# Edge counts as two halves of eight nodes, and bucket ranks from sums of one-hots

## The edit

The 16 nodes of a group are taken as two halves of 8. Each half has its own first chunk (`mid`, a second entry of `starts`) and four chunks, and its one-hots have 25 x 8 = 200 columns. A group thus has eight chunk steps of 200 and 192 columns, where it had six of 400 and 384. The products write every second run of 8 columns of the same banks. Before the stage it is tested that four chunks suffice for every half.

```diff
 def pair_keys(g, q, first):
-    six = bass.ds(first, CG)
-    return v.scalar_tensor_tensor(pair_in[q % 2], minus_group[:, six], minus_base[:, bass.ds(g, 1)], pair_key[:, six],
-                                  ALU.is_equal, ALU.mult)
+    mid = v.value_load(starts[0:1, bass.ds(g + 4 * P, 1)], min_val=0, max_val=NC)
+    for at, base, half in ((first, minus_base, 0), (mid, minus_mid, 1)):
+        four = bass.ds(at, CH)
+        ins = v.scalar_tensor_tensor(pair_in[q % 2][:, half * CH:half * CH + CH], minus_group[:, four], base[:, bass.ds(g, 1)],
+                                     pair_key[:, four], ALU.is_equal, ALU.mult)
+    return ins
 def pair_hots(g, q):
-    for k in range(CG):
+    for k in range(2 * CH):
         v.tensor_scalar(pair_hot[q % 2][:, k, :], count_key[:], pair_in[q % 2][:, k:k + 1], None, ALU.is_equal)
...
 first = pe.value_load(starts[0:1, bass.ds(g, 1)], min_val=0, max_val=NC)
+mid = pe.value_load(starts[0:1, bass.ds(g + 4 * P, 1)], min_val=0, max_val=NC)
-for k in range(CG):
-    low = lo_ring[:, bass.ds((first + k) & (LO_RING - 1), 1), :].rearrange("p a f -> p (a f)")
-    pe.matmul(b0[:, 0:w0], low[:, 0:P], pair_hot[q % 2][:, k, 0:w0], start=k == 0, stop=k == CG - 1)
-    pe.matmul(b1[:, 0:GW - w0], low[:, P:2 * P], pair_hot[q % 2][:, k, 0:GW - w0], start=k == 0, stop=k == CG - 1)
+for half, at in enumerate((first, mid)):
+    cols = slice(half * HALF, (half + 1) * HALF)
+    to0 = b0[:, 0:w0].rearrange("p (h d) -> p h d", d=GN)[:, :, cols]
+    to1 = b1[:, 0:GW - w0].rearrange("p (h d) -> p h d", d=GN)[:, :, cols]
+    for k in range(CH):
+        low = lo_ring[:, bass.ds((at + k) & (LO_RING - 1), 1), :].rearrange("p a f -> p (a f)")
+        hots = pair_hot[q % 2][:, half * CH + k, :].rearrange("p (h d) -> p h d", d=HALF)
+        pe.matmul(to0, low[:, 0:P], hots, start=k == 0, stop=k == CH - 1)
+        pe.matmul(to1, low[:, P:2 * P], hots[:, 0:HI - 1, :], start=k == 0, stop=k == CH - 1)
```

```diff
-    v.tensor_tensor(bucket_hot[j % 2], ..., ALU.is_equal).then_inc(s("bucket_hot"), 1)
+    hot, two, four = bucket_hot[j % 2], bucket_sum2[j % 2], bucket_sum4[j % 2]
+    link(v.tensor_tensor(hot, ..., ALU.is_equal))
+    pairs = hot.rearrange("p (k two) b -> p k two b", two=2)
+    link(v.tensor_tensor(two, pairs[:, :, 0, :], pairs[:, :, 1, :], ALU.add))
+    pairs = two.rearrange("p (k two) b -> p k two b", two=2)
+    v.tensor_tensor(four, pairs[:, :, 0, :], pairs[:, :, 1, :], ALU.add).then_inc(s("bucket_hot"), 1)
...
-    for k in range(BLK - 1):
-        pe.matmul(at[:, (k + 1) * NBK:BLK * NBK]..., ones16[:], hot[:, k:k + 1, :].to_broadcast([P, BLK - 1 - k, NBK]), ...)
+    pe.matmul(at...[:, :, 1, :], ones16[:], hot...[:, :, 0, :], start=False, stop=False)
+    for k in range(0, BLK // 2, 2):
+        pe.matmul(at[:, (2 * k + 2) * NBK:(2 * k + 4) * NBK]..., ones16[:], two[:, k:k + 1, :].to_broadcast([P, 2, NBK]), ...)
+    pe.matmul(at[:, BLK // 2 * NBK:BLK * NBK]..., ones16[:], four[:, 0:1, :].to_broadcast([P, BLK // 2, NBK]), ...)
     pe.matmul(held_out, ident16[:], l3_held[:], start=True, stop=False)
-    for k in range(BLK):
-        ins = pe.matmul(held_out, ident16[:], hot[:, k, :], ...)
+    for k in range(BLK // 4):
+        ins = pe.matmul(held_out, ident16[:], four[:, k, :], ...)
```

More of the change, by code:

```diff
@@ L33 @@
 CG = 6
+HALF = GN // 2
+CH = 4
 A_SPLIT = 25
@@ L124, in build @@
         adjacency_block = adjacency.rearrange("(b p q) f -> p b (q f)", p=P, q=TG)
-        starts_dram = dram("starts_dram", [4 * P], i32)
+        starts_dram = dram("starts_dram", [8 * P], i32)
         ident = sb("ident", [P, P])
@@ L180, in build @@
         at += BLK * NBK
+        bucket_sum2 = [arena[:, at + q * BLK // 2 * NBK // 2:at + (q + 1) * BLK // 2 * NBK // 2].bitcast(f16).rearrange("p (k b) -> p k b", b=NBK) for q in range(2)]
+        at += BLK // 2 * NBK
+        bucket_sum4 = [arena[:, at + q * BLK // 4 * NBK // 2:at + (q + 1) * BLK // 4 * NBK // 2].bitcast(f16).rearrange("p (k b) -> p k b", b=NBK) for q in range(2)]
+        at += BLK // 4 * NBK
         lo_in = arena[:, at:at + TG * K]
@@ L237, in build @@
         twice = sb("twice", [P, D])
-        count_key = sb("count_key", [P, HI * GN], i16)
+        count_key = sb("count_key", [P, HI * HALF], i16)
         io256 = sb("io256", [P, 2 * P], f16)
@@ L241, in build @@
         is_group = sb("is_group", [P, 4])
-        minus_base = sb("minus_base", [P, NG])
+        minus_base, minus_mid = sb("minus_base", [P, NG]), sb("minus_mid", [P, NG])
         group_first, group_past = sb("group_first", [P, 4]), sb("group_past", [P, 4])
         first_chunk, last_chunk = sb("first_chunk", [P, 4]), sb("last_chunk", [P, 4])
-        first_chunk_i = sb("first_chunk_i", [P, 4], i32)
-        starts = sb("starts", [1, 4 * P], i32)
+        group_mid, mid_chunk, span = sb("group_mid", [P, 4]), sb("mid_chunk", [P, 4]), sb("span", [P, 4])
+        first_chunk_i = sb("first_chunk_i", [P, 8], i32)
         verdict = sb("verdict", [P, 4])
@@ L267, in build @@
         for q in range(2):
[L268 to L271, removed]
+            pair_hot.append(hid_T[:, at:at + 2 * CH * HI * HALF // 2].bitcast(f16).rearrange("p (c f) -> p c f", c=2 * CH))
+            at += 2 * CH * HI * HALF // 2
+            pair_in.append(hid_T[:, at:at + 2 * CH])
+            at += 2 * CH
         lo_ring = hid_T[:, at:at + LO_RING * P].bitcast(f16).rearrange("p (c f) -> p c f", c=LO_RING)
-        assert at + LO_RING * P <= NP
+        at += LO_RING * P
+        starts = hid_T[0:1, at:at + 4 * P + NG].bitcast(i32)
+        assert 3 * NCT <= at and at + 4 * P + NG <= NP
         count_bank = [(4, 5), (0, 1)]
@@ L378, in _ @@
             sp.wait_ge(s("starts_moved"), 16)
-            sp.dma_start(starts[:], starts_dram.rearrange("(a n) -> a n", a=1)).then_inc(s("starts_moved"), 16)
+            sp.dma_start(starts, starts_dram[0:4 * P + NG].rearrange("(a n) -> a n", a=1)).then_inc(s("starts_moved"), 16)
             flat_sorted = l3_sorted[FRONT:FRONT + NBK * CAP, :].rearrange("(p a) d -> p (a d)", p=P)
@@ L587, in _ @@
             ch.link(pool.memset(minus_max[:], -COUNT_MAX))
-            ch.link(pool.iota(count_key[:], pattern=[[1, HI * GN]], base=1, channel_multiplier=0, **exact))
+            ch.link(pool.iota(count_key[:], pattern=[[1, HI * HALF]], base=1, channel_multiplier=0, **exact))
             ch.link(pool.iota(io256[:], pattern=[[1, 2 * P]], base=1, channel_multiplier=0, **exact))
@@ L591, in _ @@
             ch.link(pool.iota(minus_base[:], pattern=[[-GN, NG]], base=0, channel_multiplier=0, **exact))
+            ch.link(pool.iota(minus_mid[:], pattern=[[-GN, NG]], base=-HALF, channel_multiplier=0, **exact))
             ch.link(pool.iota(group_first[:], pattern=[[GN * P, 4]], base=0, channel_multiplier=GN, **exact))
+            ch.link(pool.iota(group_mid[:], pattern=[[GN * P, 4]], base=HALF, channel_multiplier=GN, **exact))
             ch.link(pool.iota(group_past[:], pattern=[[GN * P, 4]], base=GN, channel_multiplier=GN, **exact))
@@ L1005, in _ @@
             link(v.tensor_scalar(is_group[:], group_first[:], float(N) - 0.5, None, ALU.is_lt))
-            for nodes, chunks in ((group_first, first_chunk), (group_past, last_chunk)):
+            for nodes, chunks in ((group_first, first_chunk), (group_mid, mid_chunk), (group_past, last_chunk)):
                 for t in range(4):
@@ L1010, in _ @@
                                          accum_out=chunks[:, t:t + 1]))
-            link(v.tensor_copy(first_chunk_i[:], first_chunk[:]))
+            v.tensor_copy(first_chunk_i[:, 0:4], first_chunk[:])
+            link(v.tensor_copy(first_chunk_i[:, 4:8], mid_chunk[:]))
             v.sem_inc(s("setup"), 1)
+            link(v.tensor_tensor(span[:], last_chunk[:], mid_chunk[:], ALU.subtract))
+            link(v.tensor_scalar(span[:], span[:], CH - 0.5, None, ALU.is_gt))
+            link(v.tensor_reduce(over_sum[:], span[:], axis=AX.X, op=ALU.add))
+            link(v.tensor_tensor(span[:], mid_chunk[:], first_chunk[:], ALU.subtract))
+            link(v.tensor_scalar(span[:], span[:], CH - 0.5, None, ALU.is_gt))
+            link(v.scalar_tensor_tensor(mid_chunk[:], group_first[:], -float(K) / GN, mid_chunk[:], ALU.mult, ALU.add))
+            link(v.tensor_scalar(mid_chunk[:], mid_chunk[:], K * (LAG + 1) - CH + 0.5, None, ALU.is_gt))
+            link(v.tensor_tensor(span[:], span[:], mid_chunk[:], ALU.add))
+            link(v.tensor_tensor(span[:], span[:], is_group[:], ALU.mult))
+            link(v.tensor_reduce(feature_top[:], span[:], axis=AX.X, op=ALU.add))
+            link(v.tensor_tensor(over_sum[:], over_sum[:], feature_top[:], ALU.add))
             link(v.tensor_tensor(last_chunk[:], last_chunk[:], first_chunk[:], ALU.subtract))
@@ L1023, in _ @@
             link(v.tensor_tensor(verdict[:, 2:3], verdict[:, 2:3], verdict[:, 3:4], ALU.add))
+            link(v.tensor_tensor(verdict[:, 2:3], verdict[:, 2:3], over_sum[:], ALU.add))
```

(30 more changed lines are left out.)

## What the kernel has to compute

```python
edge_index = jnp.stack([src, dst])        # 200,000 edges, sorted by dst
# layers 1 and 2 sum rows over the same edges, six times in all
h = jax.ops.segment_sum(x[src], dst, num_segments=n)
# layer 3 sums edge attributes by the source node
seg = edge_index[0]
sums = jax.ops.segment_sum(edge_attr, seg, num_segments=n)
```

## The kernel as it stood

| | |
|---|---|
| median of 3 | 4792.33 us (4792.01 to 4797.96) |
| profiled execution, its time | 4790.63 us |
| profiled execution, its span | 4788.9 us |
| TensorE products busy | 3273.0 us (68%) |
| TensorE weight loads busy | 2089.3 us (44%) |
| VectorE busy | 2520.1 us (53%) |
| ScalarE busy | 1530.6 us (32%) |
| GpSimd busy | 3178.4 us (66%) |
| chain, by engine | PE 39%, POOL 30%, issue 14%, DVE 7% |

### Its profile

The page is one execution under the profiler, slowest core; times in us unless marked ns, Lnnn a source line. Parts: engine busy times, 40 slices in busy tenths (PEclk is TensorE's granted clock), DMA queues, the critical chain, the costliest instruction groups (busy, mean ns, idle before and its releaser), DMA issues.

```text
span 4788.9 us, 94079 instructions
## 1 busy us (share of the span) xinstructions
PE 3273.0 (68%) x23495; PEld 2089.3 (44%) x23496; DVE 2520.1 (53%) x7582; ACT 1530.6 (32%) x3833; POOL 3178.4 (66%) x3156
## 2 busy tenths in 40 slices
PE   5588888888889888888464365165376265477277
PEld 2244444444444444444254254154255254356165
DVE  5487877778877877787631211411231221231498
ACT  3233333333333333333322122121222122122098
POOL 0277777777777777776277777877757777767700
PEclk8699999999999999999787687587568587669699
DMA  5444444444444444444165275175137255337376
GB/s 173 140 99 103 99 99 99 102 99 101 100 101 102 98 98 98 102 98 100 37 233 184 86 233 169 64 230 170 68 126 252 80 202 170 101 117 224 80 283 235
DMA packets 505437, 641.28 MB, mean 134 GB/s; under 512 B 323429, under 2 KB 380099, under 8 KB 499054
## 3 DMA queue, kind: packets, MB, share of 16 engines
q1 hardware_dynamic: 342845, 489.07, 32.0%
q0 software_dynamic: 101760, 110.75, 10.7%
q10 hardware_dynamic: 60720, 40.23, 2.7%
HBM read 446.94 MB, written 189.43 MB: 133 GB/s over the span
## 4 chain that ended last, share of the span: by engine, by line
PE 39%; POOL 30%; issue 14%; DVE 7%; DMA 3%; DVEq 1%; ACT 1%; SPq 0%; POOLq 0%; ACTq 0%
POOL l_sorted L659 30%; PE bank L1659 13%; PE bank L1664 9%; PE bank L1660 7%; PE bank L1690 2%; DVE hid_T L1501 1%; DMA ld_all<-l_sorted 1%; PE bank L1688 1%; PE bank L1786 1%; PE bank L1792 1%; PE bank L1852 1%; DVE hid_T L1257 1%; DVE hid_T L1236 1%; PE bank L1696 1%; DVEq L1245 1%
## 5 line engine op out<-in xcount | busy, mean ns | idle before, releaser
L659 POOL DMA_INDIRECT l_sorted<-arena,l_pos x1568 | 1647.4, 1051 | 626.8 <-issue 479.9
L644 POOL DMA_INDIRECT ld_all<-rel_table,rel_and_z x1564 | 1525.9, 976 | 726.6 <-issue 645.3
L1659 PE MATMUL bank<-hid_T 128*128 128x400 f16 x2346 | 825.9, 352 | 258.1 <-issue 128.5
L1660 PE MATMUL bank<-hid_T 128*128 128x384 f16 x2346 | 793.4, 338 | 0.0
L1257 DVE TENSOR_SCALAR hid_T<-count_key,hid_T 128x400 f16<-128x400 int16 x2346 | 625.9, 335 | 215.6 <-PE bank L1664 196.1
L1736 PE MATMUL bank<-ld_all 128*128 128x256 fp8e4 (+1 forms) x3822 | 476.9, 292 | 150.5 <-DMA ld_all<-adjacency 83.8
L1659 PEld LDWEIGHTS bank<-hid_T 128*128 x2346 | 228.8, 98 | 752.7 <-issue 748.8
L1664 PE MATMUL bank<-ld_all,arena 128*32 x4692 | 534.8, 233 | 0.1
L717 ACT CAST ld_all<-bank 128x400 fp8e4<-128x400 f32 x391 | 191.1, 489 | 1018.2 <-PE bank L1664 930.7
L1736 PEld LDWEIGHTS bank<-ld_all 128*128 128x128 f16 x3822 | 393.4, 108 | 224.1 <-issue 155.7
L1736 PE MATMUL bank<-rel_and_z,ld_all 128*128 128x256 fp8e4 x3528 | 428.7, 285 | 68.7 <-DMA rel_and_z<-adjacency 68.4
(11 more groups left out here) (258 smaller groups left out, 4290.6 us busy)
## 6 DMA issues: line engine op xcount, KB each, us to landing
ld_all<-adjacency SPq DMA_DIRECT2D x72, 1568.0 KB
rel_and_z<-adjacency SPq DMA_DIRECT2D x72, 1568.0 KB
l_sorted<-zeros SPq DMA_DIRECT2D x147, 424.0 KB
arena<-in_edge_attr SPq DMA_DIRECT2D x195, 256.0 KB
ld_all<-l_sorted SPq DMA_DIRECT2D x33, 1277.5 KB, 5.9
adjacency<-ld_all ACTq DMA_DIRECT2D x391, 98.0 KB
rel_table<-ld_all SPq DMA_DIRECT2D x49, 520.0 KB, 3.5
l_sorted<-arena,l_pos POOLq DMA_INDIRECT x1568
```

The source lines that it names most:

```text
L644: pool.indirect_dma_start(ring[:, c % RING, 0:TW], None, rel_table, bass.IndirectOffsetOnAxis(ap=rel_i[:, c:c + 1], axis=0)).then_inc(s(f" ...
L659: pool.indirect_dma_start(l3_sorted, bass.IndirectOffsetOnAxis(ap=l3_pos[0:parts, n * SB_K + k:n * SB_K + k + 1], axis=0), rows16[q][0:par ...
L1659: pe.matmul(b0[:, 0:w0], low[:, 0:P], pair_hot[q % 2][:, k, 0:w0], start=k == 0, stop=k == CG - 1)
L1660: pe.matmul(b1[:, 0:GW - w0], low[:, P:2 * P], pair_hot[q % 2][:, k, 0:GW - w0], start=k == 0, stop=k == CG - 1)
```

## Measured

The edit cost 16.4% of the run time.

| | before | after |
|---|---|---|
| median | 4793.33 us (8 runs) | 5580.41 us (8 runs) |
| ratio, 95% interval | | 1.1638 (1.1625 to 1.165) |
| span of the profiled execution | 4788.9 us | 5577.6 us |

The page of the kernel after: busy time by engine, granted TensorE clock in 40 slices, the chain by engine, and one DMA queue (packets, MB, share).

The account below looks back on a forecast made before the run. TensorE, held by its sequencer's time per step, was taken to bound the edge stage; steps, second read and rank block net +0.5 to +0.9 us on 391 groups, +200 to +350 us less overlap: 5030 us, 4890 to 5170.

Parts of the forecast that it names:

- A step costs 0.46 us whatever its columns: Edge stage, TensorE: sequencer time sets a count step; eight for six at 0.43 to 0.46 us add 0.7 to 0.9 us per group.
- the prediction's other side: Edge stage: step follows its columns, about 0.33 us, eight cost 2.64 us; 4710 us in all; chance of faster 0.13.
- The second register read adds 0.1 to 0.3 us per group: Edge stage, TensorE: the added read lengthens the 0.88 us of issue by an estimated 0.1 to 0.3 us per group.
- The rank block gives back 0.2 us per group: Edge stage, TensorE: 588 columns for 1,372 and two small products for eight save about 0.45 us per two groups.
- VectorE gives no cushion: Edge stage: VectorE idles 0.55 us per group before its compares, but gets roughly 0.5 us per group of added work.
- Other stages do not change: Outside the edge stage: no change in time.

## Review

### Why the prediction was right in its direction and wrong in its size

The main cause: in the edge stage TensorE is held up by the register instructions between its products, and the change gives it more of them: 399 instructions of register arithmetic, most of them for addresses, and 16 register reads per trip of eight groups, where it had 311 and 8. A trip took 59.34 us for 43.24, and 48.9 trips make up the 787 us. The change halved the columns, which did not set the time, and added two chunk steps and one register read per group, which did. With `first + 4` in place of the second read the kernel took 5308.5 us, 272 us less (this form also spares the row products, the six pairs of products behind a group's count steps, two address instructions per group). With two of the eight steps left out it took 5313.7 us, 267 us less. With `first + 2`, whose steps share sums already worked out, it took 4984.7 us: 324 us less than with `first + 4`, with the same products, columns and reads and 64 address instructions a trip fewer. In that last form, with one read and no more register arithmetic per trip than before (311), 596 of the 787 us were gone. What was left, 4.1 us a trip, lay at the trip's end (6.5 us for 2.05).

Point by point:

- *A step costs 0.46 us whatever its columns* was right at the clock of the kernel before. Eight steps took 3.58 us with 200 and 192 columns, six 2.84 us with 400 and 384 (2.76 at the full clock). Where the addresses were ready, the very same narrow products followed after 0.08 to 0.09 us, 0.17 us a step, so a step that followed its columns would have been far below the 0.33 us of the prediction's other side. The term was forecast at +0.7 to +0.9 us per group and measured 5.98 / 8 = +0.75. The columns did count in 21 of 240 groups of the kernel before that ran wholly or partly at the lower clock: there six wide steps took 3.61 us.
- *The second register read adds 0.1 to 0.3 us per group* is the step that failed. The gaps in which it lies grew by 5.9 us a trip, 0.73 us per group. In the trace one such read keeps TensorE's sequencer for 0.76 us, from its first instruction to the next line's: about 0.30 us for the load from SBUF, some 0.2 us of register instructions, and the spaces between. The prediction took its size from no row, though the kernel before has such a read, with the same 0.30 us of load, ahead of every group. The reads come one after the other, and the row products ahead of them hide nothing: a pair of them takes 0.23 us and is itself held by its own address instructions. Behind a rank block the first read had cost nothing: at 1228 us of the trace its load starts 0.2 us after the block's first product, and the block's 18 products, with fixed addresses, wait in line and go on for 1.36 us. The Trainium skill's page "Advanced Engine Details and Errata", in its section "Sequencer and Instruction Queues", says that an engine's instructions are pushed into a queue while control instructions are executed by the sequencer's own microcode; this trace agrees, with the gap of -0.09 us behind the long rank block. Nine products hide less (0.84 us at the full clock), and there are two reads to hide: a gap of 0.85 us opened where there had been none. With `first + 4` in place of the second read this gap was 0.08 us, and the one ahead of the other groups fell from 1.59 to 0.91 us.
- *The rank block gives back 0.2 us per group* was too high for this kernel: 0.06. Alone, on the kernel before, the block gave 2.0 us a trip (0.26 per group) and lost 1.1 of it in the gaps, 42 us in all (0.9%). Here it ran mostly at the lower clock, where it took 1.45 us; at the full clock it took 0.84.
- *The granted clock* was not in the sum. It averaged 0.97 in the middle of the stage before and 0.61 after, that is mostly the lower of the levels of 1.2 and 2.4 GHz; TensorE now stood idle for 0.85 to 1.6 us on average ahead of a group and 4.2 us at a trip's end. It lengthened the rank blocks, but not the count steps: eight narrow ones took 3.59 us in groups at the lower level and 3.58 in the others.
- *The row products*, whose code nobody changed, were put at nothing and went from 1.34 to 1.67 us per group: 2.57 us a trip, some 126 us. Most of it (1.6 us) is address instructions again, eight per group for six, because the count steps, now in two halves of four, no longer work out all the sums that the row products use; with `first + 4`, and so six of them again, 1.63 of the 2.57 us were gone. The clock hardly moves their spacing: with `first + 2` the first and the last row product of a group started 1.23 us apart in 140 groups at the full clock and 1.21 us in 84 at the lower. What makes up the last 0.9 us stays open.
- *VectorE gives no cushion* was wrong as to its work: it waited longer for TensorE, 1.55 us per group for 0.55. But its loop grew from 257 to 340 instructions a trip, and behind its branch it stood 3.7 us for 1.07, while 5.3 pieces of 8 KB of instructions were fetched a trip against 0.3. With the same loop 40 places further on the fetches fell to 0.3 a trip, TensorE's gap at the trip's end fell from 4.20 to 2.0 us and the changed kernel took 5471.5 us, so they account for 109 us; 100 places further on, in a kernel with less for TensorE to do, they stayed. The Trainium skill's page "Runtime: NRT & Kernel Launch", section "Instruction fetch mechanics", says that a taken branch out of the window of instructions kept forces a fetch before execution goes on; the traces agree, with the pause right behind the branch and two of the fetches in it.
- *Other stages do not change* was right: what follows the last product of the edge stage took 2459 us before and 2466 us after.

The prediction's own terms add up to +0.6 to +1.0 us per group; it wrote +0.5 to +0.9. Measured were 16.10 / 8 = +2.01: steps 0.75, the gaps of the reads 0.73, row products 0.32, the trip's end 0.27, the rank block -0.06. So beside the read, which was mis-sized, two terms that the sum put at nothing, the row products and the trip's end, make up 0.59. The forms that did gain were the rank block alone (4756 us, 0.9% less), and one read with six narrow steps and the loop in a good place (4723.65 us in one execution, but with counts left out).

### What to carry to other kernels

Read the spacing of products against their columns, and look at what the sequencer does in between: where a step is held by computed addresses and register reads, fewer columns gain nothing and each further step costs its whole fixed time. See which sums of addresses later products share with earlier ones: shortening one run of steps can leave the next to work them out. Count every register read as serial (0.76 us each here) unless a run of instructions with fixed addresses stands ahead of it, and remember that shortening that run uncovers the read. When a loop body grows, look at the instruction queue of the page: the place of a loop in memory can decide whether it is fetched anew on each trip.
